# A rope unit as one product with crosswise copies on ScalarE, in a causal transformer block with split-float32 attention

## The chip, the cores and the metric

One Trainium2 chip, all eight of its cores. The kernel is one program; every core runs it on its own data, and the cores don't exchange anything. Each of the four batch rows goes to two cores: both compute keys and values of the first 512 positions and of their own half, and each core returns 512 rows of the output. The metric is the device time of the slowest core in microseconds (us).

## The reference, cut to what matters

Input x is 4 x 1024 x 128. Four residual blocks follow each other:

```python
x = x + attention(layernorm(x))     # 16 heads, head width 8 (content) + 32 (rope)
x = x + ffn(layernorm(x))           # ternary weights, 128 -> 512 -> 128, exact gelu
x = x + rwkv(layernorm(x))          # clamp, exp, two decaying scans over time, ratio, sigmoid gate
x = x + ffn(layernorm(x))
```

The part that the change touches is the rotary embedding of the queries and keys (`d2` is 16):

```python
x1, x2 = x[..., :d2], x[..., d2:]
rot = concatenate([-x2, x1], axis=-1)
return x * cos + rot * sin
```

Queries are made from `q_c = x @ W_q` by `q_c @ W_qrope` (rank 64), keys by `x @ W_krope` (128 to 512 columns). Scores are a causal softmax over 40 features a head, the values go through `W_o`.

## The kernel before, in words

The 1024 positions that a core holds are two halves of 512. The attention works in 16 **stages** (`STAGES`, line 54): 4 chunks of 256 query positions by 4 groups of 4 heads. Each stage has two passes. In pass one, **pieces** (`piece`, 192 in all) compute scores with queries on the partitions; VectorE takes their row maxima out of PSUM (lines 1058 and 1061). `join` and `split` turn a stage's maxima into two rows of the query stack, and a DMA of SyncE writes them there (line 1337, `m_parts`, semaphore `m_in`). In pass two, **steps** (`step`, 160) compute the scores again with keys on the partitions and the maxima subtracted, ScalarE takes the exponential (line 880), and `values` (80) multiplies by V into one accumulating PSUM bank. A stage's first step waits for its `m_in`.

Float32 precision at the rate of the reduced format comes from splitting each query and key into a high and a low part. The stacks `q_stack` and `k_stack` hold three such parts one under the other. What fills them is a **rope unit**: one half of the positions, one head group, queries or keys. There are 16 units, in the order of `UNIT_ORDER` (line 44: 0, 1, 2, 3, 8, 4, 5, 9, 6, 10, 7, 11, 12, 13, 14, 15). One unit before the change is this chain:

1. TensorE makes two products of 128 x 512: the rows as they are (`raw`) and the same rows with the two halves exchanged (`swapped`), both at line 600; for the second the weights hold 64 columns more in each group (`RW` = 192).
2. VectorE multiplies the first by cos into `low` (line 1028) and the second by the signed sine into `high` (line 1034), each out of its PSUM bank.
3. POOL adds the two in SBUF (line 1226).
4. ScalarE rounds the sum into `high` (line 858), VectorE subtracts to get `low` (line 1040).
5. Units 0 to 7 go by `restack` (TensorE, line 613, two matmuls for each of 4 heads, by the 0/1 matrix `pick`) and by `stacked` copies into the stacks (three heads on ScalarE, line 864, one on VectorE, line 1046). Units 8 to 15 go by `fill`: POOL issues three DMAs of 256 KB (line 1236), and for units 12 to 15 six more of 64 KB (line 1243).

Buffers: units 0 to 7 share three slots of `rope`/`rope_f`; a unit may start to write its slot when the unit three before it has been restacked (`slot_free`). PSUM has 8 banks: one for the accumulator, three shared ones, and two rings of two that serve rope work too until pieces and steps begin.

All engines' work follows **one list of jobs**, `ORDER`. `make_order` writes it by rules; `place` then gives each PSUM result the bank that has been unused longest. Each engine walks the whole list and does the jobs that are its own, so an engine's instructions run strictly in this order, and a job that waits holds up everything behind it on its engine. In the list before, the second half's layer norm `("ln", "pro1")` stands on VectorE ahead of `content_low` and of unit 0's `low`; POOL issues `pick` and four rows of the stacks (`flag_rows`) right behind the first layer norm's power.

Loads at the start: ScalarE's queue brings constants, `w_early` in two parts (the second, with the rope weights, is `[128, 1664]`, 832 KB), SyncE's queue `x` and the rope table, half by half. The second half of `x` is issued when the rope weights have landed (`early_rope_in`).

Behind the last step comes a **tail** that has to do the last 256 rows' block chain: project, ffn, rwkv, ffn.

## Time and profile before

| what | us |
|---|---|
| time before, median of 2 runs | 351.02 (349.31 to 352.74) |
| the profiled execution's own time | 353.24 |
| its span, first to last instruction (core 3, the slowest) | 351.2 |
| spans of the eight cores | 342.6 to 351.2 |
| TensorE busy in the span | 297.2 (85%) |
| VectorE busy | 201.3 (57%) |
| ScalarE busy | 148.8 (42%) |
| POOL busy | 82.8 (24%) |
| first step (pass two begins) | 83.76 from the span's start |
| last step's exponential | 309.2 |

The span is what the trace shows; the time has 2.0 us around it. Busy time on TensorE counts a float32 product of 512 columns as two instructions, whose durations overlap a little. "Clock" is the share of TensorE's clock that was granted: 1.0 is 2.4 GHz, 0.5 is 1.2 GHz.

### The profile page before, as it was taken

How to read it: one execution, taken by the hardware profiler on the slowest of the kernel's cores; microseconds unless marked ns; L12 is line 12 of the kernel's file. 1: busy time of each engine (PE TensorE's matmuls, PEld its weight loads, DVE VectorE, ACT ScalarE, POOL GpSimd, SP SyncE). 2: the span in 40 equal slices, each digit the busy share in tenths (PEclk: the TensorE clock that was granted, in tenths of full speed). 3: DMA queues.
4: the chain of work that ended last, by engine and by line, in shares of the span. 5: the costliest groups of instructions: out<-in, count | busy, mean ns of one | idle time of the engine just before them, and what ended most of it. 6: DMA issues, size and time to landing. Idle time of an engine off the chain costs nothing. (4 is left out here: it accounts for less than half of the span.)

```text
span 351.2 us, 4960 instructions; the slowest of 8 cores (342.6 to 351.2 us)
## 1 busy us (share of the span) xinstructions
PE 297.2 (85%) x1684; PEld 178.4 (51%) x1684; DVE 201.3 (57%) x605; ACT 148.8 (42%) x291; POOL 82.8 (24%) x108
## 2 busy tenths in 40 slices
PE   0869997978995969998899899887999989949747
PEld 0415553534453444665565557554566655526634
DVE  3237366676464564775887772877683865120460
ACT  2123443422222123564545564434466556742612
POOL 4222152443060512450308800100000002000030
PEclk9995798997576695999999999999899998995987
DMA  7913543565182370993100000000000000000000
GB/s 226 134 23 72 74 78 48 76 94 85 17 115 23 57 80 2 135 126 51 61 4 0 4 1 2 0 1 2 2 2 0 3 1 2 3 0 0 0 16 17
DMA packets 6633, 14.37 MB, mean 41 GB/s; under 512 B 1706, under 2 KB 2602, under 8 KB 6602
## 3 DMA queue, kind: packets, MB, share of 16 engines
q0 software_dynamic: 3344, 8.43, 18.1%
q1 hardware_dynamic: 2688, 4.40, 6.9%
q10 hardware_dynamic: 576, 1.23, 1.2%
q8 instruction: 14, 0.23, 0.3%
q14 instruction: 11, 0.09, 0.1%
HBM read 4.22 MB, written 0.26 MB: 13 GB/s over the span
## 5 line engine op out<-in xcount | busy, mean ns | idle before, releaser
L880 ACT ACTIVATE probs<-b_ps 128x512 f32<-128x512 f32 (+1 forms) x160 | 86.5, 555 | 120.6 <-PE b_ps L666 65.5
L637 PE MATMUL a_ps<-k,q 121*128 121x512 f32 (+2 forms) x192 | 79.3, 444 | 11.0 <-DVE mx L1061 8.1
L1058 DVE CUSTOM_DVE_ANT_0 a_ps<-a_ps,future_strip 128x128 f32<-128x128 f32 (+3 forms) x128 | 62.2, 499 | 38.8 <-PE a_ps L637 37.7
L661 PE MATMUL b_ps<-q,k 123*128 123x256 f32 x320 | 74.5, 322 | 8.3 <-DMA q<-m_parts 8.0
L661 PEld LDWEIGHTS b_ps<-q,k 123*128 123x128 f32 x320 | 57.6, 206 | 24.8 <-DMA q<-m_parts 9.0
L637 PEld LDWEIGHTS a_ps<-k,q 121*128 121x128 f32 x192 | 37.1, 204 | 47.7 <-DVE mx L1061 20.2
L1061 DVE TENSOR_REDUCE mx<-a_ps 128x1 f32<-128x512 f32 x64 | 44.0, 687 | 23.9 <-PE a_ps L637 23.0
L685 PE MATMUL acc<-probs,v_all 128*32 128x256 f32 (+1 forms) x640 | 50.3, 388 | 0.0
L1216 POOL TENSOR_TENSOR rstd<-var_eps,half_neg 128x2 f32<-128x2 f32 (+1 forms) x10 | 8.3, 830 | 119.3 <-DVE var_eps L984 119.3
L1226 POOL TENSOR_TENSOR rope_f<-rope_f 128x512 f32<-128x512 f32 x14 | 17.8, 1273 | 73.7 <-DVE rope_f L1034 73.7
L666 PE MATMUL b_ps<-future_rows,ident_b 128*128 128x256 bf16 x64 | 19.7, 308 | 0.0
L685 PEld LDWEIGHTS acc<-probs,v_all 128*32 128x32 f32 x640 | 12.9, 111 | 11.2 <-issue 1.1
L1058 DVE DVE_READ_ACCUMULATOR2_ANT mx<- 128x1 f32 x128 | 17.9, 140 | 0.0
L552 PE MATMUL shared<-consts,xn 128*128 128x128 f32 x26 | 5.2, 314 | 12.5 <-DVE xn L994 12.5
L600 PE MATMUL shared<-qkvT,w_early 64*128 64x512 f32 x20 | 15.3, 899 | 0.0
L858 ACT ACTIVATE rope<-rope_f 128x512 fp32r<-128x512 f32 x14 | 8.8, 630 | 15.3 <-POOL rope_f L1226 15.2
L613 PE MATMUL shared<-rope,pick 128*96 128x512 f32 x38 | 14.0, 485 | 1.1 <-DVE probs L1028 1.1
L1040 DVE TENSOR_TENSOR rope<-rope_f,rope 128x512 fp32r<-128x512 f32 x14 | 9.6, 687 | 7.6 <-ACT rope L858 7.6
L613 PE MATMUL b_ps<-rope,pick 128*96 128x512 f32 x26 | 10.3, 510 | 3.8 <-issue 3.2
L977 DVE BATCH_NORM_STATS2 stats<-xs 128x6 f32<-128x128 f32 x28 | 6.4, 281 | 9.2 <-DMA xs<-x 9.0
L994 DVE TENSOR_SCALAR xn<-xs,mv,rstd 128x128 f32<-128x128 f32 x28 | 8.7, 363 | 4.5 <-POOL rstd L1216 4.5
L552 PEld LDWEIGHTS shared<-consts,xn 128*128 128x128 f32 x26 | 3.6, 160 | 13.9 <-issue 8.8
(202 smaller groups left out, 386.1 us busy)
## 6 DMA issues: line engine op xcount, KB each, us to landing
q<-rope POOLq DMA_DIRECT2D x12, 256.0 KB, 6.0
k<-rope POOLq DMA_DIRECT2D x6, 256.0 KB, 6.2
k<-probs POOLq DMA_DIRECT2D x6, 256.0 KB, 5.7
table<-rope_table SPq DMA_DIRECT2D x2, 512.0 KB, 11.3
w_early<-early ACTq DMA_DIRECT2D x1, 832.0 KB, 8.3
q<-cont SPq DMA_DIRECT2D x12, 64.0 KB
k<-cont SPq DMA_DIRECT2D x12, 64.0 KB
q<-cont POOLq DMA_DIRECT2D x12, 64.0 KB, 7.7
```

The source lines that it names most:

```text
L552: ins = nc.tensor.transpose(ps[:, i * P:(i + 1) * P], xn[:, i, :], ident)
L600: give(nc.tensor.matmul(ps[:, :], w[:, start:start + P], src, start=True, stop=True), kind, u)
L613: ins = nc.tensor.matmul(ps[0:3 * ROPE, :], pick[:, start:start + 3 * ROPE], part, start=n == 0, stop=n == 1)
L637: nc.tensor.matmul(a_ps[n % A_RING][:, 0:wide], q_stack[i // HB][0:FLAG_ROW + 1, HG * g + h, i % HB * P:(i % HB + 1) * P], k_stack[kh][0:F ...
L661: ins = nc.tensor.matmul(ps[:, hh * Q:(hh + 1) * Q], k_stack[j // HB][0:NROW, h, j % HB * P:(j % HB + 1) * P], q_stack[c * Q // H][0:NROW, ...
L666: ins = nc.tensor.matmul(blocks, ident_b[:], future_rows[:].unsqueeze(1).broadcast_to([P, 2, P]), start=False, stop=True)
L685: ins = nc.tensor.matmul(acc[32 * h:32 * h + VW, lo:Q], v_all[:, j, a:a + VW], row[:, h % 2 * Q + lo:(h % 2 + 1) * Q], start=(j == 0), sto ...
L880: nc.scalar.activation(dst, src, ACT.Exp, scale=SCALE).then_inc(probs_ready, 1)
L1040: nc.vector.tensor_tensor(low, rope_plain(u)[1], high.bitcast(F32), ALU.subtract).then_inc(rope_low, 1)
L1058: ins = nc.vector.tensor_tensor_reduce(ps, ps, future_strip[:, H - width:H], 1.0, NEVER, ALU.add, ALU.max, accum_out=dst)
L1061: ins = nc.vector.tensor_reduce(dst, ps, AX.X, ALU.max)
L1226: nc.gpsimd.tensor_tensor(low, low, high, ALU.add).then_inc(rope_added, 1)
```

## The change

Each unit has one product. ScalarE copies its two halves crosswise out of PSUM into `high` (`swap`), VectorE multiplies the bank by cos behind that (`rotate`), POOL multiplies `high` by the sine in place and then adds. The weights lose their 64 extra columns (the second part of `w_early` is 1152 columns). `make_order` and its rules are gone: the list of jobs is a table of 861 entries (before 877: 16 `swapped` and 32 multiplications went, 16 `rotate` and 16 `swap` came).

```diff
-RW = P + P // 2
-EARLY = dict(w_kv=KVR, w_q=QR, w_dec=P, w_vdec=P, w_qrope=G * RW, w_krope=G * RW, w_o=C)
+HALF = P // 2
+EARLY = dict(w_kv=KVR, w_q=QR, w_dec=P, w_vdec=P, w_qrope=G * P, w_krope=G * P, w_o=C)
...
+JOB_TABLE = """
+turned:pro0 ln:pro0 turn:pro0 ln_apply:pro0 kv_mean:0 rotate:0 kv:0 kv_scale:0 low:0 raw:0 swap:0 qT_copy:0 kvT_copy:0 qT:0 kvT:0 high:0 flag_rows
+raw:1 swap:1 content_high:0:1 content_fill rotate:1 content:0:1 content_high:0:0 swap:2 content_low:0:1 stacked:0:0 content_low:0:0 content:0:0
+ln:pro1 raw:2 restack:0:0 rotate:2 stacked:0:1 high:1 stacked:0:2 restack:0:1 stacked:0:3 restack:0:2 swap:3 low:1 restack:0:3 v_copy:0 raw:3
...
+join:0 restack:5:3 low:6 kvT_copy:1 piece:8 high:6 v:1 v_copy:1 piece:9 maximum:0 restack:6:0 stacked:6:0 swap:7 restack:6:1 piece:10 restack:6:2
...
+stacked:7:3 piece:15 join:1 pairs piece:16 piece:17 maximum:1 piece:18 step:0 setup piece:19 piece:20 content:1:1 piece:21 step:1 piece:22 high:12
+piece:23 split:1 step:2 content_high:1:1 low:12 swap:13 raw:13 content_high:1:0 content_low:1:1 join:2 piece:24 content:1:0 piece:25 step:3 piece:26
+piece:27 piece:28 maximum:2 step:4 fill:12 content_low:1:0 piece:29 piece:30 step:5 piece:31 values:0 step:6 values:1 split:2 acc:0 step:7 join:3
...
             def rope_rows(u):
...
+                ps = take("raw", u)
+                give(nc.tensor.matmul(ps[:, :], w[:, g * P:(g + 1) * P], src, start=True, stop=True), "raw", u)
...
+            def swap(u):
+
+                ps = full(act, "raw", u)
+                slot_free(act, u)
+                high, low = rope_plain(u)
+                nc.scalar.activation(high[0:HALF, :], ps[HALF:P, :], ACT.Copy)
+                nc.scalar.activation(high[HALF:P, :], ps[0:HALF, :], ACT.Copy).then_inc(half_turned, 1)
...
+            def rotate(u):
...
+                dve.wait_ge(half_turned, TURN_OF[u] + 1)
                 freed(nc.vector.tensor_tensor(low, ps[:, :], table[:, 0, cols], ALU.mult), "raw", u)
-
-            def swapped_product(u):
-                cols = slice(u // MOVED * H, (u // MOVED + 1) * H)
-                ps = full(dve, "swapped", u)
-                high, low = rope_plain(u)
-                freed(nc.vector.tensor_tensor(high, ps[:, :], table[:, 1, cols], ALU.mult), "swapped", u)
...
             def rope_sum(u):
                 high, low = rope_plain(u)
+                cols = slice(u // MOVED * H, (u // MOVED + 1) * H)
+                if u % MOVED == 0:
+                    pool.wait_ge(table_in[u // MOVED], 16)
+                pool.wait_ge(half_turned, TURN_OF[u] + 1)
+                nc.gpsimd.tensor_tensor(high, high, table[:, 1, cols], ALU.mult).then_inc(rope_turned, 1)
+                pool.wait_ge(rope_turned, TURN_OF[u] + 1)
                 read(pool, "raw", u)
-                read(pool, "swapped", u)
                 nc.gpsimd.tensor_tensor(low, low, high, ALU.add).then_inc(rope_added, 1)
...
-                elif kind == "swapped_mul":
+                elif kind == "rotate":
                     rope_sum(*at)
```

What the table does to the engines' own sequences at the start: VectorE does `kv_mean:0 rotate:0 kv_scale:0 low:0 rotate:1 content_low` (twice) and only then `ln:pro1`; POOL does its root and unit 0's two operations before `flag_rows`; ScalarE does `swap:0` ahead of the latent copies. `UNIT_ORDER` is the same. The number of pieces ahead of steps 8, 16, 24 and 32 is 37, 51, 59 and 67 (before 36, 52, 60 and 68), and up to the end the counts stay within three of the old ones.

## Rows read from the trace of the kernel before

**Rows 1.** The cores: span and mean granted TensorE clock.

```profile
core 1: 342.6 us, clock 0.905
core 3: 351.2 us, clock 0.883
```

**Rows 2.** Stretches: us, then busy us (xcount) by engine, PEclk, DMA share, GB/s.

```profile
0.00:26.50 26.50, 13.95 (x34) 6.05 (x34) 8.70 (x34) 5.38 (x9) 8.83 (x17) 0.98 0.66 127
26.50:41.00 14.50, 13.76 (x33) 7.88 (x34) 7.88 (x14) 6.29 (x14) 3.82 (x3) 0.56 0.46 74
41.00:84.00 43.00, 37.38 (x129) 19.82 (x127) 29.45 (x79) 16.70 (x33) 19.04 (x22) 0.95 0.48 70
84.00:140.00 56.00, 48.00 (x192) 25.32 (x191) 30.66 (x105) 14.09 (x29) 14.51 (x24) 0.65 0.44 56
140.00:308.00 168.00, 155.35 (x1173) 98.81 (x1169) 112.40 (x338) 92.01 (x179) 32.16 (x38) 0.98 0.14 21
```

**Rows 3.** The rope products (line 600) alone: stretch, TensorE busy, weight loads, clock, DMA.

```profile
26.50:84.00 57.50, 22.78 (x40) 7.55 (x40) 0.86 0.47 71
84.00:140.00 56.00, 11.33 (x12) 3.42 (x12) 0.65 0.44 56
```

**Rows 4.** TensorE timeline: one unit's two products at either clock (start, us).

```profile
50.07 1.98 PE L600 MATMUL shared<-qkvT,w_early 64*128 64x512 f32 x4
...
91.33 3.78 PE L600 MATMUL shared<-qkvT,w_early 64*128 64x512 f32 x4
```

**Rows 5.** Groups of instructions: xcount, busy us, mean ns, idle before and its releaser.

```profile
L1226 POOL TENSOR_TENSOR rope_f<-rope_f 128x512 f32<-128x512 f32 x14 | 17.8, 1273 | 73.7 <-DVE rope_f L1034 73.7
...
L1040 DVE TENSOR_TENSOR rope<-rope_f,rope 128x512 fp32r<-128x512 f32 x14 | 9.6, 687 | 7.6 <-ACT rope L858 7.6
L858 ACT ACTIVATE rope<-rope_f 128x512 fp32r<-128x512 f32 x14 | 8.8, 630 | 15.3 <-POOL rope_f L1226 15.2
...
L1034 DVE TENSOR_TENSOR rope_f<-shared,table 128x512 f32<-128x512 f32 x8 | 5.5, 688 | 3.6 <-PE shared L600 3.6
...
L832 ACT ACTIVATE qkvT<-shared 64x512 f32<-64x512 f32 x1 | 0.6, 592 | 4.0 <-PE shared L558 4.0
```

**Rows 6.** ScalarE timeline: two copies back to back out of PSUM.

```profile
43.07 1.08 ACT L864 ACTIVATE k<-b_ps 96x512 fp32r<-96x512 f32 x2 [2.02 <-PE b_ps L613]
```

**Rows 7.** Timelines of VectorE and TensorE around 25 us.

```profile
23.17 0.87 DVE L977 BATCH_NORM_STATS2 stats<-xs 128x6 f32<-128x128 f32 x4 [5.84 <-DMA xs<-x]
...
25.78 0.68 DVE L1040 TENSOR_TENSOR rope<-rope_f,rope 128x512 fp32r<-128x512 f32 x1
...
26.56 1.99 PE L613 MATMUL b_ps<-rope,pick 128*96 128x512 f32 x4 [3.23 <-issue]
```

**Rows 8.** Timelines of the start: SyncE's issue, POOL's issue, TensorE, POOL.

```profile
9.94 0.35 SPq L1356 DMA_DIRECT2D xs<-x  x1
...
7.07 0.81 POOL L1288 DMA_DIRECT2D pick<-head_picks  x1
...
10.27 1.89 PE L565 MATMUL shared<-w_early,probs 128*128 128x32 f32 x8 [0.78 <-ACT probs L812]
...
13.99 2.60 PE L600 MATMUL a_ps<-probs,w_early 128*128 128x512 f32 x4
...
13.43 1.04 POOL L1220 TENSOR_TENSOR kv_rms<-kv_mean,half_neg 128x4 f32<-128x4 f32 x1 [3.44 <-DVE kv_mean L1008]
```

**Rows 9.** DMA issues of the start: KB each, median us to landing.

```profile
pick<-head_picks POOLq DMA_DIRECT2D x1, 288.0 KB, 6.3
```

**Rows 10.** Timelines: POOL issues a fill, and the first step of stage 2.

```profile
97.20 1.66 POOL L1236 DMA_DIRECT2D q<-rope  x3
...
109.15 0.80 PE L661 MATMUL b_ps<-q,k 123*128 123x256 f32 x2 [4.41 <-DMA q<-m_parts]
```

**Rows 11.** Line 994 from 31 us to 35 us (ns min/median/max), and POOL's timeline there.

```profile
L994 DVE TENSOR_SCALAR xn<-xs,mv,rstd x4: 332/333/978, 32.2 to 33.6; 128x128 f32<-128x128 f32 x4
...
31.80 1.27 POOL L1226 TENSOR_TENSOR rope_f<-rope_f 128x512 f32<-128x512 f32 x1 [2.73 <-DVE rope_f L1034]
```

More of the change, by code:

```diff
@@ new lines @@
+stacked:1:2 restack:2:0 raw:8 swap:8 stacked:1:3 stacked:2:0 stacked:2:1 kv:1 kv_mean:1 stacked:2:2 high:3 restack:2:1 restack:2:2 low:3 restack:2:3
+stacked:2:3 maxima raw:4 piece:0 swap:4 raw:5 high:8 restack:3:0 swap:5 rotate:4 stacked:3:0 restack:3:1 low:8 restack:3:2 stacked:3:1 piece:1
+stacked:3:2 piece:2 rotate:5 restack:3:3 qT:1 high:4 restack:4:0 low:4 piece:3 stacked:3:3 qT_copy:1 low:5 raw:9 rotate:9 fill:8 restack:4:1
+stacked:4:0 piece:4 high:5 swap:9 kv_scale:1 stacked:4:1 restack:4:2 stacked:4:2 stacked:4:3 swap:6 raw:6 restack:4:3 high:9 piece:5 rotate:6
@@ new lines @@
+stacked:5:0 low:9 piece:6 kvT:1 restack:5:0 fill:9 stacked:5:1 restack:5:1 restack:5:2 raw:10 rotate:10 stacked:5:2 stacked:5:3 raw:7 swap:10 piece:7
+join:0 restack:5:3 low:6 kvT_copy:1 piece:8 high:6 v:1 v_copy:1 piece:9 maximum:0 restack:6:0 stacked:6:0 swap:7 restack:6:1 piece:10 restack:6:2
+piece:11 high:10 restack:6:3 stacked:6:1 swap:11 high:7 stacked:6:2 raw:11 low:10 rotate:7 rotate:11 low:7 raw:12 swap:12 split:0 high:11 stacked:6:3
+piece:12 stacked:7:0 low:11 stacked:7:1 piece:13 restack:7:0 fill:10 piece:14 rotate:12 stacked:7:2 restack:7:1 restack:7:2 restack:7:3 fill:11
@@ new lines @@
+low:13 step:9 piece:39 join:4 values:3 fill:13 piece:40 acc:1 rotate:14 out:1 values:4 normalise:1 step:10 piece:41 maximum:4 piece:42 step:11
+piece:43 piece:44 step:12 piece:45 step:13 step:14 acc:2 split:4 piece:46 piece:47 values:5 join:5 piece:48 out:2 values:6 piece:49 maximum:5 piece:50
+step:15 split:5 step:16 normalise:2 values:7 acc:3 piece:51 piece:52 raw:15 piece:53 step:17 piece:54 step:18 out:3 piece:55 join:6 high:14 step:19
+swap:15 piece:56 normalise:3 step:20 values:8 values:9 rotate:15 low:14 step:21 step:22 piece:57 heads:0 step:23 piece:58 step:24 piece:59 high:15
@@ L270, with job @@
+"""
+def make_order():
+    def job(text):
+        kind, *at = text.split(":")
+        return (kind, *(int(a) if a.isdigit() else a for a in at))
+    return [job(text) for text in JOB_TABLE.split()]
 READ_BY = dict(
-    raw="raw_mul", swapped="swapped_mul", restack="stacked", turn="turned", qT="qT_copy", kv="kv_mean", kvT="kvT_copy", content="content_low",
+    raw="rotate", restack="stacked", turn="turned", qT="qT_copy", kv="kv_mean", kvT="kvT_copy", content="content_low",
     v="v_copy", maximum="split", out="normalise", heads="heads_copy", project="project_add", abs_sum="scales", hidden="gelu",
@@ L273 @@
     ffn_out="ffn_add", rk="clamp", rv="kv_mul", rr="tanh", rwkv_out="rwkv_add")
+FIRST_READER = dict(content="content_high", raw="swap")
 def place(jobs):
@@ L946, in _ @@
                     set_v(*at)
+                elif kind == "swap":
+                    swap(*at)
                 elif kind == "high":
@@ L1305, in _ @@
                     kv_root(*at)
[L1306 removed]
+                elif kind == "rotate":
                     rope_sum(*at)
```

206 lines of the change are left out of this document (47 added, 159 removed).

## The prediction

> **What bounds the kernel now.** I read the cores first: the slowest spans 351.2 us at a mean clock of 0.883, the fastest 342.6 us at 0.905, with the same instructions [rows 1]. The reader should see that a part of the time is TensorE's clock, and that TensorE must then carry it. The busy time by stretches says so [rows 2]: from 140 to 308 us, where pass two runs, TensorE is busy 155.4 of 168.0 us at a clock of 0.98, VectorE 112.4, ScalarE 92.0. Before that it is busy too: 13.8 of 14.5 us, 37.4 of 43.0, 48.0 of 56.0; in these three no other engine passes 70%. In the first and third of them the clock is 0.56 and 0.65, so TensorE is busy partly because it is slow. The chain of work by line has few of its steps above half a per cent of the span, so I don't rest on it; where TensorE stands still is read from its timeline.
>
> Two standstills matter. At 26.56 TensorE starts unit 0's restack after 3.23 us of nothing. The cause is on VectorE: the second layer norm waited 5.84 us for `xs`, started at 23.17, and unit 0's `low`, queued behind it, ran at 25.78 [rows 7]. And at 109.15 stage 2's first step had waited 4.41 us for the DMA of its maxima, while the large fills that POOL had begun to issue at 97.20 were in flight [rows 10].
>
> **What a unit costs.** Its two products hold TensorE 1.98 us at 2.4 GHz and 3.78 us at 1.2 GHz [rows 4]. Line 600 in total: 22.8 us for ten units (40 instructions, four a unit) before the first step, 11.3 us for three units after it [rows 3]. The change removes half of each.
>
> What it adds lies on the other engines. ScalarE: two copies of 64 x 512 a unit. One such copy took 592 ns [rows 5], two of 96 x 512 back to back 1.08 us together [rows 6], so 1.08 us a unit. No row shows a copy between other partitions than its own; I bound it by 1.08 and by twice 0.63, the slowest copy of 512 columns in these rows, 1.26 us, and take 1.08, the nearer form. POOL: one more operation of 128 x 512, with two operands in SBUF like the sum, 1.27 us [rows 5]. VectorE: one multiplication of 0.69 us less [rows 5].
>
> From 26.5 to 84 us (57.5 us, ten units) the loads become, from [rows 2, 3, 5]: TensorE 13.8 + 37.4 - 11.4 = 39.8 us; ScalarE 6.3 + 16.7 + 10.8 = 33.8; POOL 3.8 + 19.0 + 12.7 = 35.5; VectorE 7.9 + 29.5 - 6.9 = 30.5. TensorE stays the fullest, but the other three are now nearly as full, and one unit goes over more hand-offs. From a finished raw product to the sum: before 0.69 (the second product is made meanwhile, 0.99) + 0.69 + 1.27 = 2.7 us behind the first mul; now 1.08 + 1.27 + 1.27 = 3.6 us. With 0.63 and 0.69 for rounding and rest [rows 5] a unit is in flight for some 5 us and more before its restack. Three slots carry it: at a period of 5.0 us a slot comes round each 15 us. So the longer chain is covered by the neighbouring units' work as long as the list lets units overlap, and the table does: `swap` of one unit stands ahead of `high` of the one before it. Without this cover each of ten units would show its 0.9 us more, 9 us.
>
> **The sum.**
>
> *Term 1, the head: -3.2 us.* Now `low:0` stands ahead of the second layer norm, so the 5.84 us wait no longer lies on it. What is late next? `kv:0` starts at 10.27 and takes 1.89; one raw product of the unit at 13.99 is half of 2.60 [rows 8], so `raw:0` is there at 13.5. Copies to 14.5; POOL, whose root of 1.04 us at 13.43 is over by then, multiplies to 15.8 and adds to 17.1. `low:0` could be ready at 18.4. But POOL issues `pick` only behind that sum, at 17.1 instead of 7.07 [rows 8], and it took 6.3 us to land [rows 9]: 23.4. The restack that started at 26.56 starts at 23.4. This DMA is the new end of the wait; between 0 (it lands no better than the old start) and -6 (the queues are emptier by then, since 256 KB of weights are gone and `xs`, issued at 9.94, is no longer behind `pick`).
>
> *Term 2, 26.5 to 84 us: -8 us.* By the rows, 11.4 us of line 600 go. I take 70%: TensorE was 89% busy in the stretch, and with 39.8 of 49.5 us it would be 80% busy. At one end nothing is gained (a unit's period is set by the hand-offs); at the other 16: the clock of the first 14.5 us was 0.56 behind the standstill, and at 0.95 its 13.8 us of work would be 8.1, 5.7 us less.
>
> *Term 3, units 13 to 15: -3 us.* Half of 11.3 is 5.7 us, but part is only more waiting for `m_in`: 4.41 us were waited for at 109.15 already, and the fills that fill the queues keep their size. The table leaves five pieces and one step between `split:2` and step 8, where eight pieces and four steps stood, so this wait has less cover, and its end may be given back here. I keep 3 of the 5.7. Bounds 0 (all of it becomes waiting) and -5.7.
>
> *Term 4, the rest of the list and collisions: +1 us.* From 140 us on every job is what it was; only neighbours change places. TensorE's idle time there is 12.6 us in all [rows 2], so the order can give back a few of these and lose as many: bounds -4 and +6. The six copies of units 13 to 15 stand between exponentials on ScalarE, which has 14.1 us of work in 56 us [rows 2]; that is cover enough, else 3.2 us.
>
> POOL's second operation a unit shares something with VectorE. VectorE's line 994 took 978 ns at 32.2 us where the three behind it took 332 or 333, and POOL's sum ran from 31.80 to 33.07 just then [rows 11]: the slow one ended with POOL's operation. The Trainium skill has the rule for it (SBUF — State Buffer, Who interferes with whom): VectorE and GpSimd share one pair of SBUF ports, and an instruction of VectorE with two SBUF inputs, or in a two-port mode, and a GpSimd instruction that reads SBUF block each other fully. The trace agrees for line 994; `low` (line 1040) has two SBUF inputs too. By that rule the unit's price is a rival below, with its sum from the rows.
>
> Sum: -3.2 - 8 - 3 + 1 = -13.2. Against the profiled execution's 353.24 this is 340.0; that execution was 2.2 us over the median of the runs shown, so against 351.02 it is 337.8, and I say 338.
>
> **The rivals.**
>
> *The hand-offs bound the units (nearly no gain).* The raw product's bank is read by ScalarE, then by VectorE; POOL works twice in a row; every engine runs in strict order, so a `swap` that waits for its product holds back `high` and three `stacked` copies, and TensorE waits for these. For it: POOL and ScalarE rise to 35.5 and 33.8 us. Against it: neither passes 70% of even the shortened stretch. Its time: term 2 becomes 0, term 3 -1, the head stays: 351 - 3 - 1 + 1 = 348. With VectorE blocked by POOL (each of ten `low` up to one POOL operation of 1.27 less its own overlap, say half, 6 us, a third of it seen by TensorE) it is 346 from the forecast's side. Together: about 347.
>
> *The clock rises (more gain).* Without the 3.23 us standstill the clock stays up from 26 to 41 us as core 1's mean suggests is possible: 5.7 us more and less of the order's losses: 331. Against: a standstill of some 3 us stays, only earlier, for `pick`.
>
> *The clock falls (slower).* TensorE loses a third of its load in a stretch where it ran at 0.95 (41 to 84 us) and may then be granted 1.2 GHz there. The rows show the fall behind idle time: 3.23 us at 26.56, then 0.56. At full clock the stretch 26.5 to 84 holds 13.8 x 0.56 + 37.4 x 0.95 = 43.2 us of work; ten products of 0.99 less leave 33.3; at half clock that is 66.6, with 3 us of waits 70, 12 us more than now. If the 48.0 us at 0.65 behind it went to half as well, 31.2 at full clock less 3 are 28.2, so 56.4 + 8 idle, 64 instead of 56. With the head's -3: 351 - 3 + 12 + 8 = 368; it is slower than before from the point at which term 2's stretch is at half clock for more than about half of its length, and a middle course gives 360. Against it: at half clock TensorE is 95% busy in this kernel [rows 2], and from just such a stretch the clock came back at 41 us. The Trainium skill has it the same way round (TensorE: Matmul & The Clock Gate, What's actually happening): throttled is the default, and activity releases it.
>
> *The change does not do what it says.* If the list were in effect the old one and the units stayed serial, only 16 products would go: that is the first rival's number.
>
> **Chances.** Forecast (333 to 344) 0.56; more gain (around 331) 0.16; hand-offs (around 347) 0.20; clock falls (around 360) 0.08. Predicted time 338. The range runs from 327 (between the rival's 331 and the sum of all best ends, 351 - 6 - 16 - 5.7 - 4 = 319) to 348; outside are the slow rival and the far ends. Two per cent, about what a measurement of this kernel can tell from no change, are 7 us, so 344 is the border: faster 0.72, within 0.20, slower 0.08.
>
> **What would show it right or wrong.** Line 600 with 32 instructions instead of 64 and about 20 us busy. The first restack near 23.4 us, its wait ended by the DMA of `pick`. The first step near 72.5 us (83.76 less terms 1 and 2); if it is at 80 or later, term 2 failed, and the waits on ScalarE's `swap` and `high` should then be long. The copies at 0.54 us apart, POOL's multiplication at 1.27. The stretch from the first step to stage 4's end some 3 us shorter. From there to the end the same 211 us or so. A clock under 0.8 between 41 and 72 us would point to the slow rival. If the gain is as large as forecast but lies behind 140 us, the forecast is right by accident: then it was the order of the list.

## The result, and the profile after

The kernel with the change takes 335.04 us (median of 11 runs, 332.63 to 335.51) against 351.91 us (10 runs, 347.22 to 357.48) for the kernel before on the same chips: 0.955 of its time, interval 0.951 to 0.959. That is 16.9 us less, where the forecast was 338, or 13.2 less. The ratio and its interval leave out executions that fell in a second, slower state, such as the profiled one of the kernel before (353.24 us), and by the rest the change is worth 15.7 us.

The slowest core's span fell from 351.2 to 333.5 us. The cores, to be held against [rows 1]:

```profile
core 4: 327.9 us, clock 0.906
core 7: 333.5 us, clock 0.908
```

The stretches of core 7 of the changed kernel, cut at 23.4 us (where the forecast had the first restack, which here comes at 28.05), at 41, at its first step (78.1), at step 24 (127) and behind step 32 (142); columns as in [rows 2]:

```profile
0.00:23.40 23.40, 10.14 (x23) 4.58 (x24) 6.07 (x21) 5.69 (x10) 8.43 (x16) 1.00 0.42 115
23.40:41.00 17.60, 16.87 (x54) 8.45 (x53) 10.14 (x22) 11.70 (x25) 10.98 (x10) 1.00 0.44 71
41.00:78.10 37.10, 27.53 (x93) 14.36 (x92) 29.13 (x70) 25.86 (x48) 31.64 (x30) 0.91 0.58 83
78.10:127.00 48.90, 44.74 (x214) 25.57 (x214) 31.84 (x111) 19.03 (x39) 17.78 (x26) 0.72 0.48 68
...
142.00:292.20 150.20, 141.79 (x1069) 89.20 (x1068) 104.61 (x306) 87.32 (x165) 23.03 (x21) 0.97 0.07 12
```

From 41 us to the first step POOL is now the fullest engine (31.6 of 37.1 us), VectorE is second, TensorE third. Behind 142 us little has changed: TensorE is busy 94% of the time.

The rope products alone (line 493 after, 600 before), over the whole span, after and then before:

```profile
0.00:333.00 333.00, 22.45 (x32) 6.06 (x32) 0.91 0.26 42
```

```profile
0.00:351.00 351.00, 40.67 (x64) 13.34 (x64) 0.88 0.27 41
```

Half of the instructions are gone, and 18.2 us of TensorE's busy time. The other engines' groups, answering to [rows 5]:

```profile
L1128 POOL TENSOR_TENSOR rope_f<-rope_f 128x512 f32<-128x512 f32 x14 | 20.3, 1448 | 4.0 <-DVE rope_f L933 3.2
L1125 POOL TENSOR_TENSOR rope_f<-rope_f,table 128x512 f32<-128x512 f32 x14 | 18.7, 1337 | 16.9 <-ACT rope_f L754 16.8
L939 DVE TENSOR_TENSOR rope<-rope_f,rope 128x512 fp32r<-128x512 f32 x14 | 12.6, 901 | 3.9 <-ACT rope L759 3.9
L753 ACT ACTIVATE rope_f<-shared 64x512 f32<-64x512 f32 x8 | 4.7, 594 | 11.5 <-PE shared L493 11.5
L754 ACT ACTIVATE rope_f<-shared 64x512 f32<-64x512 f32 x8 | 4.7, 589 | 0.1
```

A crosswise copy costs 594 and 589 ns, the same as the straight one of 592. The sum on POOL (line 1128) went from 1273 to 1448 ns, `low` on VectorE (line 939, before 1040) from 687 to 901.

Where the time went is best seen between marks that both kernels have: TensorE's first transpose (`turn`), first restack, and steps 0, 8, 24, 32, 96 and the last. Each column is the time from the mark before to its own; `tail` runs from the last step to the end. I took the start of each mark from TensorE's instructions on each core, and of the eight cores the median. A second line gives how much of each stretch had a granted clock of 0.5. Medians don't add up exactly, and a few missing matmul records can shift a mark by a step.

```
us                 turn  restack  st 0   st 8  st 24  st 32  st 96   last   tail  | span
before              8.5    18.7   57.2   24.8   36.3    7.6   86.2   66.7   42.8  | 349.0
  at 1.2 GHz        0.0     0.9   16.2   18.0   22.5    0.0    0.0    0.0   20.5  |  78.5
after              10.0    16.5   50.1   21.1   25.6   13.7   88.3   61.9   42.8  | 329.4
  at 1.2 GHz        0.0     0.0   10.4   16.9    6.8    0.2    6.8    0.0   20.5  |  66.6
```

Three places gain: the head 2.2 us, the units up to the first step 7.1, and the steps from 0 to 24 14.4 (61.1 to 46.7, of which 10.7 between steps 8 and 24). From step 24 to the last 3.4 are given back (+6.1, +2.1, -4.8), and 1.5 us more pass before the first transpose.

These 1.5 us are not an even shift. On cores 0, 2, 4 and 7 of the changed kernel the first transpose comes at 11.2 to 11.7 us, on the other four at 8.1 to 8.9, and it follows the landing of the first half of `x`. VectorE's first statistics on core 7 and on core 1:

```profile
7.58 0.87 DVE L880 BATCH_NORM_STATS2 stats<-xs 128x6 f32<-128x128 f32 x4 [6.32 <-DMA xs<-x]
```

```profile
4.36 0.87 DVE L880 BATCH_NORM_STATS2 stats<-xs 128x6 f32<-128x128 f32 x4 [3.10 <-DMA xs<-x]
```

The steps' waits show what went there. TensorE's timeline after the first step, waits for the maxima only; in [rows 10] the one of step 8 was 4.41 us, and a second before step 16 was 2.61:

```profile
115.83 0.51 PE L554 MATMUL b_ps<-q,k 123*128 123x256 f32 x2 [2.72 <-DMA q<-m_parts]
...
140.88 0.80 PE L554 MATMUL b_ps<-q,k 123*128 123x256 f32 x2 [3.69 <-DMA q<-m_parts]
```

Step 8, near 101 us on this core, waits for nothing. In the kernel before VectorE had made its maxima at 99.85 and SyncE issued the DMA at 100.21; POOL had begun a fill of three large and six smaller transfers at 97.20. A stage's maxima go in two transfers of 4 KB; the second was issued at 100.86, and the step that waits for both started at 109.15, 8.9 us after the first issue. TensorE had been ready at 104.74, 4.5 us after it. In the new list the first part of the fill goes out before the maxima are there (VectorE makes them at 93.54), and the rest beside them:

```profile
84.84 1.63 POOL L1138 DMA_DIRECT2D q<-rope  x3 [5.99 <-DVE rope L939]
91.81 1.67 POOL L1145 DMA_DIRECT2D q<-cont  x3 [5.34 <-DVE cont L921]
93.47 1.61 POOL L1145 DMA_DIRECT2D k<-cont  x3
103.83 1.71 POOL L1138 DMA_DIRECT2D q<-rope  x3 [6.09 <-DVE rope L939]
```

Step 8 also stands later behind its maxima than before: it starts 7 us after SyncE issued their first transfer at 93.90.

### The profile page after: what moved, and what is told of

Same layout as the page of the kernel before. It is cut to its first block and busy times, and to the rows that moved or that the text cites. A ratio compares the mean times of both kernels' runs of the same rounds, so it can differ in the third digit from the quotient of the medians.

```text
span 333.5 us, 4930 instructions; the slowest of 8 cores (327.9 to 333.5 us)
## 1 busy us (share of the span) xinstructions
PE 278.5 (83%) x1652; PEld 167.5 (50%) x1652; DVE 201.6 (60%) x589; ACT 169.7 (51%) x325; POOL 107.0 (32%) x124
## 3 DMA queue, kind: packets, MB, share of 16 engines
q0 software_dynamic: 3344, 8.43, 18.7%
## 5 line engine op out<-in xcount | busy, mean ns | idle before, releaser
L781 ACT ACTIVATE probs<-b_ps 128x512 f32<-128x512 f32 (+1 forms) x160 | 84.6, 553 | 88.1 <-PE b_ps L554 43.8
L554 PE MATMUL b_ps<-q,k 123*128 123x256 f32 x320 | 73.0, 326 | 8.8 <-DMA q<-m_parts 6.4
L554 PEld LDWEIGHTS b_ps<-q,k 123*128 123x128 f32 x320 | 55.4, 206 | 30.0 <-ACT probs L781 14.8
L960 DVE TENSOR_REDUCE mx<-a_ps 128x1 f32<-128x512 f32 x64 | 44.0, 688 | 16.0 <-PE a_ps L530 15.2
L578 PE MATMUL acc<-probs,v_all 128*32 128x256 f32 (+1 forms) x640 | 48.2, 384 | 0.4 <-ACT oT L787 0.2
L1125 POOL TENSOR_TENSOR rope_f<-rope_f,table 128x512 f32<-128x512 f32 x14 | 18.7, 1337 | 16.9 <-ACT rope_f L754 16.8
L1128 POOL TENSOR_TENSOR rope_f<-rope_f 128x512 f32<-128x512 f32 x14 | 20.3, 1448 | 4.0 <-DVE rope_f L933 3.2
L446 PE MATMUL shared<-consts,xn 128*128 128x128 f32 x22 | 4.6, 323 | 16.5 <-DVE xn L897 16.5
L939 DVE TENSOR_TENSOR rope<-rope_f,rope 128x512 fp32r<-128x512 f32 x14 | 12.6, 901 | 3.9 <-ACT rope L759 3.9
L897 DVE TENSOR_SCALAR xn<-xs,mv,rstd 128x128 f32<-128x128 f32 x28 | 12.1, 484 | 4.5 <-POOL rstd L1113 4.5
L446 PEld LDWEIGHTS shared<-consts,xn 128*128 128x128 f32 x22 | 2.9, 161 | 17.6 <-issue 11.5
L1138 POOL DMA_DIRECT2D q<-rope x12 | 6.7, 567 | 13.4 <-DVE rope L939 13.4
L753 ACT ACTIVATE rope_f<-shared 64x512 f32<-64x512 f32 x8 | 4.7, 594 | 11.5 <-PE shared L493 11.5
```

The costliest lines, as they stand in the source:

```text
L554: ins = nc.tensor.matmul(ps[:, hh * Q:(hh + 1) * Q], k_stack[j // HB][0:NROW, h, j % HB * P:(j % HB + 1) * P], q_stack[c * Q // H][0:NROW, ...
L578: ins = nc.tensor.matmul(acc[32 * h:32 * h + VW, lo:Q], v_all[:, j, a:a + VW], row[:, h % 2 * Q + lo:(h % 2 + 1) * Q], start=(j == 0), sto ...
L781: nc.scalar.activation(dst, src, ACT.Exp, scale=SCALE).then_inc(probs_ready, 1)
L897: ins = nc.vector.tensor_scalar(xn[:, i, :], xs[:, rows.start + i, :], mv[:, i, 0:1], rstd[:, i:i + 1], ALU.subtract, ALU.mult)
L939: nc.vector.tensor_tensor(low, rope_plain(u)[1], high.bitcast(F32), ALU.subtract).then_inc(rope_low, 1)
L960: ins = nc.vector.tensor_reduce(dst, ps, AX.X, ALU.max)
```

## The experiments

Ratios are to the kernel before, run on the same chip. The change has two parts that can be taken apart: the unit and the list.

**The unit alone.** The new unit with the old rules; `swap` and `rotate` stand where the products' multiplications stood.

```diff
-                return [("raw", u), ("swapped", u)]
+                return [("raw", u)]
...
-                return [("raw_mul", u), ("swapped_mul", u)]
+                return [("swap", u), ("rotate", u)]
```

> The new rope unit (one product, crosswise copies, sine on POOL) with the list of jobs written by the old rules: swap and rotate stand where the two multiplications stood. Theory A (the freed TensorE time is the gain, the list adds the head): about 341 us, 10 to 11 us under the kernel before. Theory B (the new list is most of the gain, the unit alone is held up by its hand-offs): 347 to 352 us. The kernel after the change is at 335.

Measured: 361.04 us, ratio 1.026 (1.020 to 1.032). The unit by itself makes the kernel 9 us slower, and both theories missed. The waits between 28 and 88 us on core 0 say where (engine, line, whom it waited for: total, times, longest):

```profile
POOL rope_f L1235 <- ACT rope_f L864: 23.1, 8, 6.5
ACT rope L869 <- POOL rope_f L1238: 12.7, 9, 2.7
DVE rope L1049 <- ACT rope L869: 10.7, 7, 2.6
...
PE shared L577 <- DVE kvn L1025: 4.9, 1, 4.9
```

and in the changed kernel, same core, from 26 to 76 us:

```profile
DVE rope_f L933 <- ACT rope_f L754: 4.8, 3, 3.0
...
POOL rope_f L1128 <- DVE rope_f L933: 3.2, 3, 1.6
...
ACT rope L759 <- POOL rope_f L1128: 2.7, 4, 1.0
```

In the old order POOL waits for ScalarE's copies, ScalarE for POOL's sum and VectorE for ScalarE's rounding: one unit after the other. The waits come through to TensorE (4.9 us at once, 2.8, 1.7), whose granted clock then falls. Core 0's stretch from 28 to 86 us, the unit alone and then the whole change:

```profile
28.00:86.00 58.00, 45.45 (x136) 25.12 (x136) 29.96 (x72) 36.32 (x70) 34.58 (x33) 0.76 0.47 69
```

```profile
28.00:86.00 58.00, 48.78 (x160) 26.25 (x159) 41.70 (x107) 38.78 (x75) 41.24 (x39) 0.84 0.59 86
```

Same length, but 136 instead of 160 matmul instructions done, at a clock of 0.76 instead of 0.84.

**The list alone.** The old unit in the new table: `raw` and `swapped` where `raw` stands, the two multiplications where `rotate` stands, `swap` left out.

```diff
-raw:1 swap:1 content_high:0:1 content_fill rotate:1
+raw:1 swapped:1 content_high:0:1 content_fill raw_mul:1 swapped_mul:1
```

> The old unit with its two products and two multiplications on VectorE, walked in the order of the new table (swapped behind raw, the second multiplication behind the first, swap left out). Theory A: only the head and small things come with the list, 347 to 349 us. Theory B: 338 to 343 us. If the two parts simply add up, the gain here and the gain of the kernel with the unit alone make 17 us together.

Measured: 341.68 us, 0.971 (0.964 to 0.978). The list alone takes 10 us off, as theory B said. So: unit +9, list -10, both -16. The parts don't add: behind the new list the unit is worth 5 to 7 us, behind the old one it costs 9. Step 8 has no wait here either.

**The saved product put back.** Each unit's product is made twice, the second overwriting the first.

```diff
+                nc.tensor.matmul(ps[:, :], w[:, g * P:(g + 1) * P], src, start=True, stop=True)
                 give(nc.tensor.matmul(ps[:, :], w[:, g * P:(g + 1) * P], src, start=True, stop=True), "raw", u)
```

> The kernel after the change, with each unit's product issued twice into the same bank (32 instructions of line 493 become 64); nothing reads more than before. It gives TensorE its old load back, and no other engine anything. Theory A (TensorE's time is what the units cost): at least 60% of the added time shows, 16 products of 1.0 to 2.1 us are 16 to 33 us, so 345 us or more. Theory B (hand-offs bound the units): the second product lies in TensorE's gaps, 336 to 340 us.

Measured: 343.86 us, 0.975 (0.969 to 0.981), 9 us over the changed kernel and between the two theories. Sixteen products are 15.8 us at 2.4 GHz (0.99 each, half of [rows 4]'s 1.98), and about 9 reach the end; by the medians of the spans it is 11 (340.4 against 329.4), and the first transpose, at 8.2 us, is not late on any core here.

**The sine on VectorE.** POOL's new multiplication moved; the rest of the change stands.

```diff
-                nc.gpsimd.tensor_tensor(high, high, table[:, 1, cols], ALU.mult).then_inc(rope_turned, 1)
+                nc.vector.tensor_tensor(high, high, table[:, 1, cols], ALU.mult).then_inc(rope_turned, 1)
```

> The kernel after the change, with the multiplication by the sine on VectorE (in place in SBUF, behind the cosine) and only the sum on POOL: POOL loses 16 operations of 1.3 us, VectorE gets 16 of 0.69 us, and a unit's way from the copies to the sum is some 0.6 us shorter. Theory A (POOL is covered): within 2 us of 335. If POOL's second operation and its blocking of VectorE cost something on the path: 328 to 332 us. If VectorE is the fuller engine there: 337 to 341 us.

Measured: 334.62 us, 0.949 (0.942 to 0.957): the changed kernel's time, as theory A said. Its groups show an effect all the same:

```profile
L1124 POOL TENSOR_TENSOR rope_f<-rope_f 128x512 f32<-128x512 f32 x14 | 19.9, 1420 | 40.2 <-DVE rope_f L934 40.2
L940 DVE TENSOR_TENSOR rope<-rope_f,rope 128x512 fp32r<-128x512 f32 x14 | 10.5, 751 | 2.8 <-ACT rope L759 2.7
```

`low` runs at 751 ns instead of 901 when POOL works once a unit. But taking 18.7 us of work from POOL, and giving VectorE a multiplication a unit for it, changes the time by nothing that these runs can tell. Whether neither is on the path or a gain and a cost cancel is not told apart.

**Fills behind the maxima, in both kernels.** Two runs ask for the mechanism at the stages' first steps: POOL issues a fill only when a given stage's maxima have landed. In the changed kernel fills 13, 14 and 15 wait for stages 4, 6 and 7; in the kernel before fills 12 and 13 wait for stages 2 and 4.

```diff
                 low_made(pool, u)
+                if u in {12: 2, 13: 4}:
+                    after = {12: 2, 13: 4}[u]
+                    pool.wait_ge(m_in[after % 2], 16 * QB * (after // 2 + 1))
```

> The kernel after the change, with one wait more on POOL: fill 13, 14 and 15 are issued only when the maxima of stage 4, 6 and 7 have landed (constants on m_in). Theory C (the 4 KB transfers of the maxima queue behind the fills, the first step of a stage stands still for them, and the clock goes to 1.2 GHz behind each standstill): the waits of 2.7 us at stage 4 and 3.7 us at stage 6 go, and with them the 7 us at half clock behind each; 326 to 331 us. Rival D (the wait is the transfer's own latency and stays wherever the fills are): 334 to 336 us.

> The kernel before the change, with fill 12 and 13 issued only when the maxima of stage 2 and 4 have landed; list and unit are the old ones. Theory C: the waits of 4.4 and 2.6 us at 109 and 131 us go and the steps 8 to 24 run at 2.4 GHz, so that most of what the new list gained there with the old unit (8 us of 10) is had without the list: 340 to 344 us. Rival D: 350 to 353 us.

Measured in the changed kernel: 334.44 us, 0.954 (0.952 to 0.955), no change and rival D's number, though its reason does not hold. The wait before step 16 is gone, that before step 32 fell from 3.69 to 2.12 us, and the 3 us gained up to step 32 are lost again behind it (stretches below). Measured in the kernel before: 343.99 us, 0.980 (0.976 to 0.984), 7 us less by two waits *added* on POOL, as theory C said. Its TensorE timeline has no wait before step 8; what is left, and POOL's wait:

```profile
115.38 0.79 PE L661 MATMUL b_ps<-q,k 123*128 123x256 f32 x2 [1.93 <-DMA q<-m_parts]
...
142.35 0.50 PE L661 MATMUL b_ps<-q,k 123*128 123x256 f32 x2 [0.54 <-DMA q<-m_parts]
```

```profile
103.66 1.66 POOL L1239 DMA_DIRECT2D q<-rope  x3 [5.88 <-DMA q<-m_parts]
```

VectorE made these maxima at 100.37; they had landed by 103.66, 3.3 us later at most, where 109.15 - 99.85 = 9.3 went by with the fill ahead. And with no standstill at step 8 the granted clock stays up: from step 8 to 24 it is at 1.2 GHz for 3.4 us instead of 22.5, and the stretch takes 27.4 us instead of 36.3. The stretch before it, which holds the wait itself, takes 19.7 instead of 24.8. That is the price of a 4 us wait here: the wait, and the 1.2 GHz behind it. By the medians 14.0 us come off between steps 0 and 24 and 4.6 are given back from there to the last step.

**The unit alone, with `swap` ahead.** To free the first run's ring, the old rules with `swap` placed next to `raw`.

```diff
-                return [("raw", u)]
+                return [("raw", u), ("swap", u)]
...
-                return [("swap", u), ("rotate", u)]
+                return [("rotate", u)]
```

> The new unit with the old rules as in the kernel with the unit alone (361 us), but swap stands right behind raw, ahead of the high of the unit before. Theory E (under the old rules ScalarE's swap waits behind the high of the unit before, and this behind POOL's two operations, so that units run one after the other): the stretch from the first restack to the first step falls from 59.5 to 50 to 54 us and the time to 351 to 355 us. Rival (the units are slow for another reason, for instance the PSUM banks or the pieces): 59 us and 359 to 362 us.

Measured: 363.97 us, 1.036 (1.031 to 1.042). That theory fell: VectorE now waits 20.6 us for ScalarE's rounding on core 0, and the units take the same 59.5 us. The place of `swap` alone is not the reason.

**A busy start.** Twenty products of ones into the accumulator's bank before TensorE's first wait (two instructions each; the bank is overwritten later).

```diff
+            pe.wait_ge(pool_set, 1)
+            for _ in range(20):
+                nc.tensor.matmul(acc[:, 0:P], ones[:], ones[:], start=True, stop=True)
             pe.wait_ge(const_in, 16)
```

> The kernel after the change, with 20 products of 128 x 128 of the ones tile on TensorE before its first wait, into the accumulator bank, which is written over later; they lie in the 8 to 11 us in which TensorE stands idle at the start. Theory F (the first products run at 1.2 GHz because nothing ran ahead of them): the stretch from the first transpose to the first restack falls from 16.5 to 12 to 14 us and the time to 331 to 333 us. If the head is bound by the chain over VectorE, POOL and the transfer of pick instead: 16 us and 335 us.

Measured: 330.01 us, 0.942 (0.937 to 0.947), 5 us under the changed kernel, a little more than theory F gave. TensorE's timeline of the changed kernel's head:

```profile
15.11 2.06 PE L493 MATMUL shared<-probs,w_early 128*128 128x512 f32 x2
...
20.96 2.07 PE L493 MATMUL b_ps<-qkvT,w_early 64*128 64x512 f32 x2
22.97 2.07 PE L475 MATMUL b_ps<-qkvT,w_early 32*128 32x512 f32 x2
24.97 2.07 PE L475 MATMUL shared<-qkvT,w_early 64*128 64x512 f32 x2
26.97 2.07 PE L493 MATMUL shared<-probs,w_early 128*128 128x512 f32 x2
28.05 1.84 PE L506 MATMUL shared<-rope,pick 128*96 128x512 f32 x2
```

and with the busy start (another core, whose first transpose was at 8.37 instead of 11.54):

```profile
0.99 6.80 PE L653 MATMUL acc<-ones 128*128 128x128 f32 x40 [0.99 <-POOL small L1201]
...
10.67 1.10 PE L493 MATMUL shared<-probs,w_early 128*128 128x512 f32 x2
...
15.16 1.68 PE L493 MATMUL b_ps<-qkvT,w_early 64*128 64x512 f32 x2
16.77 2.07 PE L475 MATMUL b_ps<-qkvT,w_early 32*128 32x512 f32 x2
...
21.86 1.84 PE L506 MATMUL shared<-rope,pick 128*96 128x512 f32 x2
```

Unit 0's product takes 1.10 instead of 2.06 us, and from the first transpose to the restack pass 13.5 us instead of 16.5. Four products of 2.07 us stand back to back right up to the restack at 28.05: in the changed kernel it is TensorE's own work at 1.2 GHz that the restack follows, not a wait. The restack's other inputs were there before that: on this core VectorE had finished `low:0` at 22.99, and `pick` had landed at 24.30.

The 5 us are not the clock's alone. From the first transpose to the restack 3.0 us are gained. The other part is that the first transpose comes at 8.1 to 8.5 us on all eight cores, where it comes 3 us later on four cores of the changed kernel, its slowest among them. Why `x` lands later there no run explains. The busy start doesn't hold the clock up for the whole head either. On its core 2, whose rows are above, TensorE stood still for 1.84 us before 14.62, waiting for the normalized latents, and the clock is down again from about 15 us on:

```profile
15.00:21.00 6.00, 6.00 (x10) 1.52 (x8) 2.07 (x3) 3.10 (x6) 5.91 (x8) 0.55 0.41 74
```

**The table up to the first step, the old rules behind.** In effect:

```diff
+head = new_table[:new_table.index(("step", 0))]
+ORDER = head + [job for job in old_rules_order if job not in head]
```

> The new unit; up to the first step the new table, from there on the jobs in the order that the old rules give. If the parts of the list simply add by stretches (medians over the cores of the runs before: up to the first step as in the kernel after the change, 76.6 us, behind it as in the kernel with the unit alone, 224.5 us up to the last step instead of 210.8), it takes 14 us more than the kernel after the change: 347 to 351 us. If the start of the table is what makes the unit pay and the rest matters little: 335 to 340 us. If the gain comes from behind the first step only: 355 us or more.

Measured: 347.69 us, 0.988 (0.982 to 0.995), as for parts that add by stretches. It has the changed kernel's stretches before the first step (16.5 and 50.6) and nearly the old ones behind it. The rest of the list is thus worth 12.7 us, the head of it 13.4 (361.0 to 347.7) to the new unit.

**What ends the head's wait.** In one run `ln:pro1` goes back ahead of `low:0` on VectorE, and `flag_rows` (the issue of `pick`) comes early; in the other only `flag_rows` comes early.

```diff
-... kv_scale:0 low:0 ... high:0 flag_rows
+turned:pro0 ln:pro0 flag_rows ... kv_scale:0 ln:pro1 low:0 ...
```

```diff
-... high:0 flag_rows
+turned:pro0 ln:pro0 flag_rows ...
```

> The kernel after the change, with two jobs back at their old places at the start: the second half's layer norm ahead of unit 0's low on VectorE, and the loads of pick and of the stack rows behind the first layer norm on POOL. The forecast's first term says that the wait for x then lies on the first restack again and costs about 3 us from the first transpose to the first restack (16.5 to 19 or more), and the time is 337 to 341 us. If TensorE's own slow clock is what ends the head: 16 to 17 us there, 335 us.

> The kernel after the change, with only the loads of pick and of the stack rows back behind the first layer norm on POOL. The forecast named the transfer of pick as the new end of the wait before the first restack: then the restack comes earlier here, 13 to 15 us behind the first transpose instead of 16.5, and the time is 332 to 334 us. The trace after the change shows no standstill ahead of the restack, so the rival is: 16 to 17 us and 334 to 337 us, with x landing later.

Measured: 335.22 us, 0.953 (0.948 to 0.959), and 335.69, 0.953 (0.948 to 0.959): both the changed kernel's time. In the first the old wait is back on VectorE,

```profile
25.06 0.87 DVE L884 BATCH_NORM_STATS2 stats<-xs 128x6 f32<-128x128 f32 x4 [5.63 <-DMA xs<-x]
...
26.46 0.69 DVE L943 TENSOR_TENSOR rope<-rope_f,rope 128x512 fp32r<-128x512 f32 x1
```

and yet that core's restack starts at 27.54, against 28.05 in the changed kernel, because TensorE has products to make until 27.5 anyway. That is core 7, the slowest. On cores 0, 3 and 5, whose first transpose was early, the restack does start right behind `low:0` (at 25.95, 25.43 and 25.28), so there the wait is hidden only in part; it doesn't reach the time. With `pick` early the head took 15.2 us, between what the two theories said; but the run with fills held, whose head is the changed kernel's, took 15.2 too. Single cores of these two runs and the changed kernel's lie at 14.2 to 16.5, so a difference of 1.3 us there says nothing.

What the head of the changed kernel lacks is seen against the list alone, which takes 14.4 us there *with* both products. On core 7 of the changed kernel VectorE waits for ScalarE's crosswise copies before `rotate:0`, and the normalized latents (`kvn`) stand behind that; TensorE has no second product to make meanwhile and stands still:

```profile
18.53 0.69 DVE L933 TENSOR_TENSOR rope_f<-shared,table 128x512 f32<-128x512 f32 x1 [2.05 <-ACT rope_f L754]
19.14 0.81 DVE L915 TENSOR_TENSOR kvn<-kvn,kv_rms 128x128 f32<-128x128 f32 x1
```

```profile
20.00 1.03 PE L467 MATMUL a_ps<-consts,kvn 128*32 128x128 f32 x4 [0.94 <-DVE kvn L915]
```

Behind it its products take 2.07 us. In the list alone, core 0, there is no such wait, and the same product takes 1.12:

```profile
16.21 0.61 PE L463 MATMUL b_ps<-consts,kvn 128*32 128x128 f32 x4
16.92 1.12 PE L490 MATMUL b_ps<-qkvT,w_early 64*128 64x512 f32 x2
```

**Three together.** Busy start, sine on VectorE, and fills 13 to 15 held, on the changed kernel.

```diff
+            for _ in range(20):
+                nc.tensor.matmul(acc[:, 0:P], ones[:], ones[:], start=True, stop=True)
...
+                nc.vector.tensor_tensor(high, high, table[:, 1, cols], ALU.mult).then_inc(rope_turned, 1)
...
+                if u in {13: 4, 14: 6, 15: 7}:
+                    after = {13: 4, 14: 6, 15: 7}[u]
+                    pool.wait_ge(m_in[after % 2], 16 * QB * (after // 2 + 1))
```

> The kernel after the change with the three edits together that were no loss alone: 20 products of ones ahead of TensorE's first wait, the sine multiplied on VectorE, and fills 13 to 15 behind the maxima. If they add up: 330 less 0 to 2 us, so 327 to 330 us. If the gain of the busy start is eaten by the other two: 331 to 335 us.

Measured: 327.02 us (325.04 to 328.39), 0.929 (0.922 to 0.936): the fastest of all, 8 us under the changed kernel and at the low end of what adding up gave. On core 0 of it the first restack's weights do wait for `pick`:

```profile
20.42 0.28 PEld L506 LDWEIGHTS shared<-rope,pick 128*96 128x96 f32 x1 [0.52 <-DMA pick<-head_picks]
```

**All runs by stretch,** the same table as above:

```
us                 turn  restack  st 0   st 8  st 24  st 32  st 96   last   tail  | at 1.2 GHz
before              8.5    18.7   57.2   24.8   36.3    7.6   86.2   66.7   42.8  | 78.5
after              10.0    16.5   50.1   21.1   25.6   13.7   88.3   61.9   42.8  | 66.6
unit alone          9.6    19.1   59.5   24.3   33.7    8.2   90.0   68.0   42.1  | 90.5
list alone          8.3    14.4   53.7   25.2   28.0   13.1   88.4   61.9   42.6  | 61.4
product twice       8.2    21.2   53.5   23.1   28.1   13.7   88.1   62.7   42.0  | 68.3
sine on VectorE     9.4    15.0   50.2   19.8   25.8   13.7   88.3   62.7   41.4  | 58.0
after, fills held   9.9    15.2   50.2   20.5   25.4   10.6   91.0   61.9   41.7  | 64.9
before, fills held  8.5    18.4   55.4   19.7   27.4    8.3   88.6   68.2   42.1  | 52.9
unit, swap ahead    9.8    19.6   59.5   25.6   35.2    8.9   88.9   68.1   41.9  | 87.0
busy start          8.4    13.5   50.5   21.0   25.8   13.3   88.4   62.0   41.5  | 70.0
table to step 0     9.7    16.5   50.6   24.1   33.8    8.3   88.3   67.7   42.6  | 70.0
norm, pick early    9.6    16.5   51.0   20.9   26.2   13.5   87.9   63.4   41.7  | 61.4
pick early          9.7    15.2   50.0   20.4   26.0   13.5   88.0   61.9   41.9  | 63.1
three together      8.4    13.3   50.2   20.3   24.3   10.2   91.9   62.0   42.1  | 59.7
```

## Why the prediction came out as it did

The sum, the sign and the range held: 335 against 338, within 327 to 348. The mechanism held only in part: of the four terms the second was about the right size for its reason, the first named a wrong end of the wait, and the third was off by a factor of nearly five. By the prediction's own parts:

*Term 1, the head: -3.2 forecast, -2.2 measured, with another end than forecast.* The 3.23 us standstill is gone, as the term said. The step that failed is "This DMA is the new end of the wait". `pick` landed at 24.30 on core 7, near the 23.4 of the forecast, but the restack came at 28.05: the term followed unit 0's way over the other engines and left out TensorE's own work ahead of the restack, which runs at 1.2 GHz on this core. It took "one raw product is half of 2.60"; [rows 8]'s 2.60 us for two products lies between [rows 4]'s 1.98 and 3.78, so the clock rose within it, while in the new head that product and four later ones took 2.06 and 2.07 each. The wait at the second layer norm (5.63 us when it is put back), which the term removes, is hidden behind these products on the slowest core. And where the old unit in the same list takes 14.4 us, the new one takes 16.5 by the medians: in the head the saved product is given back, by a wait for the new hand-off and the slow products behind it. The size of that is uncertain, as single cores of the changed kernel lie at 14.5 to 16.5. The first restack is at a median of 26.0 us over the cores, where it was at 27.5.

The 1.5 us more before the first transpose are in no term. In eight of the runs, the changed kernel among them, exactly four cores, one of each pair 0/1, 2/3, 4/5 and 6/7, start their first transpose at 10.3 us or later; in the kernel before (also with fills held), the list alone, the product twice, the busy start and the three together no core does. The eight are those with the new unit and nothing more for TensorE to do. So regular a pattern is hardly scatter, and its cause is open.

*Term 2, the units up to the first step: -8 forecast, -7.1 measured.* The price list was nearly right: two copies of 0.59 us, so 1.18 a unit instead of 1.08, and nothing for the crossing; POOL's multiplication 1.34 instead of 1.27, its sum 1.45 instead of 1.27, `low` 0.90 instead of 0.69. Its condition, "as long as the list lets units overlap, and the table does", is what the experiments show most plainly: 59.5 us without the table, 50.1 with it. So the first rival, hand-offs that bound the units, is real and larger than priced: it would have given 347, and the unit alone gives 361. Product and clock share the rest. Between the list alone and the whole change ten units save 9.9 us of TensorE's work at 2.4 GHz, and the stretch is 3.6 us shorter, while its time at 1.2 GHz rises from 0.0 to 10.4 us, which by an estimate costs half of that, 5.2. So what TensorE no longer has to do seems in part paid for by a lower clock; that fits the product made twice, where the time at 1.2 GHz there is down to 4.3 us, but no run holds the clock fixed.

*Term 3, units 13 to 15: -3 forecast, -14.4 measured from step 0 to 24.* This is the term that was mis-sized, far outside its bounds of 0 and -5.7. The prediction saw the 4.41 us wait of step 8 and the fill beside it, and expected the new list to leave less cover, "so its end may be given back here". The opposite happened: the list moves the fill out from ahead of the maxima, and the step comes 7 us behind their issue instead of being ready after 4.5, so its cover grew; no wait is left there. Which of the two removed it in the new list is not told apart. With it goes most of the 1.2 GHz behind it: 22.5 us from step 8 to 24 become 6.8. The old kernel with two fills held shows that the fill alone can do it, without anything else of the change (36.3 to 27.4 us, all in all 7 us). Of the 10.7 us between steps 8 and 24, 8.3 come with the list alone.

*Term 4, the rest of the list and collisions: +1 forecast, +3.4 measured from step 24 to the last,* within its bounds. The stretch from step 24 to 32 is 6.1 us longer, and much the same in every kernel with the whole list, but only 3.0 longer when the fills are held: fills 14 and 15 now stand between those steps (POOL issues them at 127.8 and 134.1), and step 32 waits 3.69 us. From step 96 to the last 4.8 us are gained, again with the list alone. The collisions that the prediction priced in a rival are there. The Trainium skill says that a VectorE instruction with two SBUF inputs contends with a GpSimd one that reads SBUF (SBUF — State Buffer, Who interferes with whom). The traces agree that the two slow each other: `low` takes 901 ns on average instead of 687. Line 897 too, the norm's application on VectorE, took 3.05 us for four while an addition of POOL ran, where three of four took 332 or 333 ns each in [rows 11]:

```profile
33.18 3.05 DVE L897 TENSOR_SCALAR xn<-xs,mv,rstd 128x128 f32<-128x128 f32 x4
```

The run with the sine on VectorE gives no sign that this reaches the end.

*The signs.* 32 instructions of the rope product: yes, 22.5 us instead of about 20. First step near 72.5: no, 78.1 on the slowest core (median about 77). From 140 us' place to the end "the same 211 us or so": from step 24, 205.6 us before (core 3) and 206.6 after (core 7). So the gain lies before that place, as forecast, but more than half of it behind the first step (11.0 us of 18.8 by the medians), where only 2 us had been put. That is near the case that the prediction calls right by accident, though it lies ahead of its 140 us: the list alone gives 8.3 us between steps 8 and 24. Forecasts too high in one term and too low in another made a good sum.

*The clock-falls rival* did not happen as a whole: time at 1.2 GHz went from 78.5 to 66.6 us. These numbers leave out the start, where the durations show 1.2 GHz and the record doesn't. By an estimate from the durations on the slowest cores that adds some 6 us before (8.4 to about 15) and 16 after (11.5 to 28), so that the whole is nearly the same in both kernels, 85 and 83. The rival's mechanism did act in three places: the head, the 10.4 us above, and the unit alone (90.5 us in all), where TensorE stands still more and ends 9 us over the kernel before.

Left open: why the units wait for each other in the old order. The waits name the circle of ScalarE, POOL and VectorE, but moving `swap` alone didn't open it, and no other single job was tried. Open too is why the first half of `x` lands some 3 us later on half of the cores. Also not tried was what in the list gives 4.8 us behind step 96. Why holding the fills moves its 3 us to behind step 32 instead of saving them wasn't looked into further.

## What to carry to other kernels

Price a standstill of the bounding engine with the clock behind it: here a 4.4 us wait for a 4 KB transfer, put there by large transfers issued just before it, was worth 7 us, and a wait added on the issuing engine removed it. When work is taken from one engine and given as extra hand-offs to three others, its worth depends on the order of jobs: test the part and the order apart, as their gains need not add, nor even have one sign. And before a wait is named as what a step starts late for, look whether its own engine was busy until then.

## What the runs showed of the hardware

- The granted clock in the rows and the durations can disagree at the start. In the changed kernel the stretches up to 41 us have a clock of 1.00, yet its products take 2.06 and 2.07 us where the same form takes 1.10 behind 6.8 us of dummy products. The durations are those of 1.2 GHz: in the busy start's run products of the same 2.07 us lie in a stretch whose recorded clock is 0.55. The Trainium skill says that throttled is the default and that activity releases it (TensorE: Matmul & The Clock Gate, What's actually happening). The runs agree: with the dummy products ahead the head is 3.0 us shorter. In the table above, zeros in the restack column can therefore hide time at 1.2 GHz.
- Two 4 KB transfers of SyncE's queue had landed only 8.9 us after the first was issued behind a fill of POOL's queue, and within 3.3 us of the maxima with no fill ahead.
- ScalarE moved 64 x 512 float32 from PSUM to the other half of the partitions in 594 ns, as fast as to its own (592).
- POOL's 128 x 512 addition took 1273 ns where VectorE was 68% busy up to the first step and 1448 where it was 79%; VectorE's subtraction 687, 751 and 901 ns as POOL's work beside it grew.
